# Moving the stationary weights of gate and up, their sums and the gathered rows to other places in SBUF

## The chip, the cores and the metric

The kernel runs on one core of one Trainium2 chip. The metric is the device time of one execution in microseconds (us). A few times are in nanoseconds (ns) and say so. The tensor names are those of the code. A "product" below is one TensorE matmul instruction with its own weight load; a "step" is the time from the start of one product to the start of the next.

## The reference

Two layers run one behind the other on 64 x 32 tokens of 512 values, in float32. Each adds to its input what a conditioning part and a feed-forward part make of it.

```
x = x + _L0_ffn_ref(_L0_cond_ref(x, ...), w1, w1_scale, w3, w3_scale, w2, w2_scale)   # silu(g) * u, INTER 1792
x = x + _L1_ffn_ref(_L1_cond_ref(x, W_gate, ..., lora_indices, 0), W, b)              # gate/up/down with LoRA, F 1376
...
g = linear_dsv3(xf, w1, w1_scale); u = linear_dsv3(xf, w3, w3_scale); y = linear_dsv3(silu(g) * u, w2, w2_scale)
...
gate = lora_add(x @ W_gate.T, x, A_gate, B_gate); up = lora_add(x @ W_up.T, x, A_up, B_up)
down = lora_add((silu(gate) * up) @ W_down.T, act, A_down, B_down)
```

The conditioning of layer 0 is a convolution with a state-space kernel and a mask by length. The last part is a product with weights of three levels, a bias and a gelu.

## The kernel before

Every float32 operand is kept as two float32r parts, `_hi` and `_lo`. `mm3` (L147 to L151) makes one exact product out of three TensorE products: weights hi with stream hi (L149), weights hi with stream lo (L150), weights lo with stream hi (L151). In the names of the profile the streamed (moving) operand stands first and the stationary weights second: `ps_g<-a_hi,gu_hi` streams `a_hi` past `gu_hi`.

The 2048 tokens are four tiles (`NT`) of 512. `a_hi` and `a_lo` hold the input of gate and up, `gu_hi` and `gu_lo` the weights of gate and up for two blocks `f` of 128 hidden values, `dn_hi` and `dn_lo` those of down, `h_hi` and `h_lo` the hidden values. The work goes in chunks of two blocks:

- Layer 0, chunks 0, 1 and 6 (`chunk`, L688): for each tile four groups of 12 products (gate and up of two blocks, `a` with `gu`), then 24 products of down (`h` streamed past `dn`). Chunk 0 has the convolution between its tiles (`a` with `toep`), chunk 1 makes the sums for what follows.
- Layer 0, chunks 2 to 5 (`seven_chunk`, L767): gate and up of two blocks and two tiles are made by seven products of half size in place of eight (`seven_products`, L733). Four of the seven stream `a`, three stream sums of inputs, `x_sum2` to `x_sum4`. The weights, partly sums too, are in `w7` (`w_hi` and `w_lo` in the profile). Each of the seven is six TensorE products.
- Between the layers (`pair`, L827): projections for LoRA, with rows gathered into `ar_raw` and split to `ar_hi`, `ar_lo`. Their results, through `tm`, are `t_hi` and `t_lo`.
- Layer 1, chunks 7 to 12 (`half_gate`, `half_up`, then the loop over `gate_up`, L851, and `down_part`, L874): gate and up as before, each with six products of 256 columns of LoRA behind them (`t` with `b_hi`, `b_lo`). In down the hidden values are the weights and `dn` is streamed. Then LoRA's hidden part (`h` with `ad_hi`, `ad_lo`). The rows for `b` and `ad` are gathered into `lr_raw` by GpSimd.
- The last chunk has the last feed-forward between its tiles (`product`, L991, in bf16: `raw` with `token_b`).

Places in SBUF follow from the order of the `sb(...)` calls: each tile lies behind the one before it, and a tile in a `with ExitStack()` of its own gives its room back, so the next ones share it. The five small tiles `ss, am, ra, cc, dq` (L202) stand between those that lie first (`t`, `a`, `dn`, `raw`, `s_act`, `h`) and the later ones (`toep`, `x_sum`, `w7`, `ar`, `lr_raw`, `b`, `ad`, `gu`).

Order around the change: the queue of SP loads `w_all` (L449, the weights of the last part, for one sum on VectorE, L1924) behind the last Toeplitz rows, then saves parts of `a` to DRAM (`kept`, L453). On ScalarE `half_b_split` (L1337) makes the first two `b_hi` of layer 1 out of `lr_raw` as soon as `ident_r` (L1334) is made.

```
pe.matmul(out_ap, st_hi, mv_hi, start=start, stop=False, skip_group_check=skip)
pe.matmul(out_ap, st_hi, mv_lo, start=False, stop=False, skip_group_check=skip)
return pe.matmul(out_ap, st_lo, mv_hi, start=False, stop=stop, skip_group_check=skip)
```

Of the kernel before, what the change touches and what calls it, by code (L numbers as in the profile page):

```python
# [53 lines left out]
def build(nc, x_t, par, d_row, length, idx, w0, sc0, w1, tab_a, tab_l, tab_bd, wq, bias, rowbase, out):  # L54
    with ExitStack() as top:
# [34 lines left out]
        with ExitStack() as same_place:  # L90
            scope[0] = same_place
            raw_r = sb("raw_r", [P, 2, 3, L], F32R)
            scope[0] = top
        raw = sb("raw", [P, 2, 3, L])
        with ExitStack() as state_space:
            scope[0] = state_space
            par_sb = sb("par_sb", [P, 4, HEADS])
            e3 = sb("e3", [P, 3, HEADS])
            sm = [sb(f"sm{i}", [P, HEADS]) for i in range(8)]
            nri = sb("nri", [P, 2, HEADS])  # L100
            wri = sb("wri", [P, 2, HEADS])
            prod = sb("prod", [P, 2, 2, HEADS])
            pin = sb("pin", [P, 9, HEADS])
            tmp = [sb(f"tmp{i}", [P, 9 * HEADS]) for i in range(4)]
            kint = sb("kint", [P, 9 * HEADS], I32)
            trig_small = (sb("sin1", [P, HEADS])[:], sb("sin2", [P, HEADS])[:])
        scope[0] = top
        with ExitStack() as four_outputs:
            scope[0] = four_outputs
            s_four = sb("s_four", [P, 4, TT])  # L110
# [3 lines left out]
        with ExitStack() as hidden_unrounded:  # L114
            scope[0] = hidden_unrounded
            h_f = sb("h_f", [P, 4, TT])
            scope[0] = top
        h_hi = sb("h_hi", [P, 2, TT], F32R)
        h_lo = sb("h_lo", [P, 2, TT], F32R)
# [85 lines left out]
        with ExitStack() as layer0:  # L205
            scope[0] = layer0
            cmask = sb("cmask", [P, KB, BATCH])
            toep_hi = sb("toep_hi", [P, HPT, L], F32R)
            toep_lo = sb("toep_lo", [P, HPT, L], F32R)
            with ExitStack() as lengths:  # L210
                scope[0] = lengths
                len_i = sb("len_i", [P, BATCH], I32)
                len_f = sb("len_f", [P, BATCH])
                pos = sb("pos", [P, KB, BATCH])
            scope[0] = layer0
            ytmp = sb("ytmp", [P, 2, 2, KB * BATCH])
            coef = [sb(f"coef{i}", [P, HEADS]) for i in range(2)]
            turns = sb("turns", [P, HEADS])
            pw = sb("pw", [P, 9, HEADS])
            k_f = sb("k_f", [NA, HPT, NB])  # L220
            drow = sb("drow", [1, HEADS])
            ixr = sb("ixr", [P, NG], I32)
            rowb = sb("rowb", [P, NG], I32)
            pow2 = sb("pow2", [P, 9])
            lgrid = sb("lgrid", [P, 64])
            shift = sb("shift", [P, 64])
            dm = sb("dm", [1, 2, HPT, NB])
            onehot = sb("onehot", [1, NA])
            zero = sb("zero", [HEADS, P])
            k_hi = sb("k_hi", [NA, 2, HPT, NB], F32R)  # L230
            k_lo = sb("k_lo", [NA, 2, HPT, NB], F32R)
            with ExitStack() as tables:
                scope[0] = tables
                theta = sb("theta", [P, HPT, 64])
                trig = sb("trig", [P, 2, HPT, 64])
                mag = sb("mag", [P, 2, HPT, NA + NB])
                S = sb("S", [P, 2, HPT, NA])
                S2 = sb("S2", [P, HPT, NA])
                Fm = sb("Fm", [P, 2, HPT, NB])
            scope[0] = layer0  # L240
            w_pad = sb("w_pad", [P, 304])
            w_all = sb("w_all", [P, KB * L])
        scope[0] = top
        with ExitStack() as sums_unrounded:
            scope[0] = sums_unrounded
            x_sum_hi_f, x_sum_lo_f = ([sb(f"x_sum{i}_{n}_f", [P, 2, 2, TT]) for i in (2, 3, 4)] for n in ("hi", "lo"))
            w7_f = [[sb(f"w7_{w}_{n}_f", [P, 7, 2 * P]) for n in ("hi", "lo")] for w in range(2)]
        scope[0] = top
        with ExitStack() as sums_of_blocks:
            scope[0] = sums_of_blocks  # L250
            x_sum_hi, x_sum_lo = ([sb(f"x_sum{i}_{n}", [P, 2, 2, TT], F32R) for i in (2, 3, 4)] for n in ("hi", "lo"))
            w7 = [[sb(f"w7_{w}_{n}", [P, 7, 2 * P], F32R) for n in ("hi", "lo")] for w in range(2)]
# [9 lines left out]
        with ExitStack() as projections:  # L262
            scope[0] = projections
            ar_raw = sb("ar_raw", [P, 2, 2 * L])
            ar_hi = sb("ar_hi", [P, 2, 2 * KB, P], F32R)
            ar_lo = sb("ar_lo", [P, 2, 2 * KB, P], F32R)
            tm = sb("tm", [P, 2, 2 * GT])
# [8 lines left out]
        lr_raw = sb("lr_raw", [P, 2, 6 * P])  # L276
        junk = sb("junk", [P, 2, L], BF16)

        b_hi = sb("b_hi", [P, 2, 2, 2 * P], F32R)
        ad_hi = sb("ad_hi", [P, 2, 2 * P], F32R)  # L280
        ad_lo = sb("ad_lo", [P, 2, 2 * P], F32R)
        b_lo = sb("b_lo", [P, 2, 2, 2 * P], F32R)
        td = sb("td", [P, TOK])
        gu_lo = sb("gu_lo", [P, 2, 2, KB, P], F32R)
        with ExitStack() as same_place:
            scope[0] = same_place
            v_f = sb("v_f", [P, 4, L])
            scope[0] = top
        gu_hi = sb("gu_hi", [P, 2, 2, KB, P], F32R)
# [86 lines left out]
        with nc.Block() as block:  # L376
            @block.sync
            def _(sp):
# [68 lines left out]
                sp.wait_ge(s_sf, 3 * NT)  # L447
                sp.wait_ge(s_kp, NT)
                sp.dma_start(w_all[:], wq.rearrange("p k n -> p (k n)")).then_inc(s_wall, 16)  # L449
                sp.wait_ge(s_ylo, 4 * NT)  # L450
# [633 lines left out]
            def _(act):  # L1084
# [250 lines left out]
                act.wait_ge(c_tp[0], NG // 2)  # L1335
# [7 lines left out]
                act.wait_ge(c_tp[1], NG // 2)  # L1343
# [947 lines left out]
```

## Time and profile before

| | us |
|---|---|
| median of 3 runs | 1131.47 (1130.99 to 1134.53) |
| the profiled execution, its own time | 1133.12 |
| its span | 1131.4 |
| TensorE busy with products | 1060.4 |
| VectorE busy | 618.2 |
| ScalarE busy | 335.6 |
| GpSimd busy | 106.3 |

The span goes from the first to the last instruction; the profiled execution's own time is 1.7 us longer, and 1.65 us over the median. Products are pipelined and each lasts longer than a step, so "busy" says that TensorE had work, not how fast it went. The pace is read from the starts. The mean granted clock over the span is 0.985 of full speed.

### The profile page before, as it was taken

The numbers are of one execution on the slowest core, as the hardware profiler recorded it, in microseconds if no ns is written. First come the engines' busy times: TensorE is split into PE (matmuls) and PEld (weight loads), VectorE is DVE, ScalarE is ACT, GpSimd is POOL, SyncE is SP. The second block draws the span as 40 slices with busy tenths as digits, with TensorE's granted clock in tenths as the row PEclk, the third lists the DMA queues.
The fourth block names the chain that finished last, engine by engine and source line by source line (L and its number), as shares of the span: only waits on it lengthen the run. The fifth ranks groups of instructions, "written<-read, shape, count | busy, mean of one in ns | idle before, by whom it ended". The sixth has DMA issues, their size and how long they took to land.

```text
span 1131.4 us, 13849 instructions
## 1 busy us (share of the span) xinstructions
PE 1060.4 (94%) x5416; PEld 882.2 (78%) x5416; DVE 618.2 (55%) x797; ACT 335.6 (30%) x539; POOL 106.3 (9%) x161
## 2 busy tenths in 40 slices
PE   1899999999999999999889999999999999998985
PEld 0788878778888888888778788888888888787863
DVE  8855388755746474534754533433433433555567
ACT  1522122333333332312431212212212212233544
POOL 4400000000000000000120101001001001111112
PEclk9999999999999999999999999999999999999989
DMA  3777210010101011210410211201201201221012
GB/s 104 240 243 245 76 56 1 1 56 1 56 0 56 0 56 37 79 53 1 151 52 21 84 28 56 84 28 56 83 28 56 83 28 56 83 57 47 28 56 84
DMA packets 27337, 73.78 MB, mean 65 GB/s; under 512 B 5346, under 2 KB 5538, under 8 KB 27170
## 3 DMA queue, kind: packets, MB, share of 16 engines
q1 hardware_dynamic: 21794, 49.65, 12.5%
q0 software_dynamic: 5504, 23.60, 7.0%
q8 instruction: 26, 0.43, 0.2%
q14 instruction: 13, 0.11, 0.0%
HBM read 66.79 MB, written 6.44 MB: 65 GB/s over the span
## 4 chain that ended last, share of the span: by engine, by line
PE 83%; DVE 10%; issue 3%; ACT 2%; DMA 2%; POOL 0%; DVEq 0%; ACTq 0%; POOLq 0%
PE ps_g L149 18%; PE ps_g L150 18%; PE ps_g L151 18%; PE ps_d L149 9%; PE ps_d L151 9%; PE ps_d L150 9%; DMA lr_raw<-in_tab_l,rows 2%; PE ps_g L1003 1%; PE ps_d L971 1%; PE ps_g L870 1%; DVE ar_lo L1934 1%; DVE acc L2073 1%; ACT a_hi L1296 1%; DVE tmp L1489 0%; DVE b_lo L1991 0%
## 5 line engine op out<-in xcount | busy, mean ns | idle before, releaser
L149 PE MATMUL ps_g<-a_hi,gu_hi 128*128 128x512 f32 x544 | 219.1, 403 | 4.1 <-DVE a_lo L1622 2.2
L151 PE MATMUL ps_g<-a_hi,gu_lo 128*128 128x512 f32 x544 | 216.0, 397 | 0.0
L150 PE MATMUL ps_g<-a_lo,gu_hi 128*128 128x512 f32 x544 | 216.0, 397 | 0.0
L149 PEld LDWEIGHTS ps_g<-a_hi,gu_hi 128*128 128x128 f32 x544 | 103.0, 189 | 26.0 <-DVE a_lo L1622 2.3
L1971 DVE TENSOR_TENSOR s_act<-s_act,ps_g 128x512 f32<-128x512 f32 x44 | 30.3, 688 | 169.5 <-PE ps_g L151 168.0
L151 PEld LDWEIGHTS ps_g<-a_hi,gu_lo 128*128 128x128 f32 x544 | 102.7, 189 | 25.1
L150 PEld LDWEIGHTS ps_g<-a_lo,gu_hi 128*128 128x128 f32 x544 | 103.0, 189 | 21.2
L1313 ACT ACTIVATE h_hi<-s_act 128x512 fp32r<-128x512 f32 x44 | 27.8, 631 | 156.1 <-DVE s_act L1971 156.1
L149 PE MATMUL ps_d<-dn_hi,h_hi 128*128 128x512 f32 x176 | 70.3, 399 | 1.9 <-DVE h_lo L1975 1.9
L362 POOL DMA_INDIRECT lr_raw<-in_tab_l,rows x40 | 38.2, 955 | 355.9 <-PE ps_g L870 330.9
L1307 ACT ACTIVATE s_act<-ps_g 128x512 f32<-128x512 f32 x44 | 26.3, 598 | 150.3 <-PE ps_g L151 150.3
L151 PE MATMUL ps_d<-dn_hi,h_lo 128*128 128x512 f32 x176 | 69.2, 393 | 0.0
L150 PE MATMUL ps_d<-dn_lo,h_hi 128*128 128x512 f32 x176 | 69.1, 393 | 0.0
L149 PE MATMUL ps_d<-h_hi,dn_hi 128*128 128x512 f32 x160 | 64.2, 401 | 4.0 <-issue 2.2
L151 PE MATMUL ps_d<-h_hi,dn_lo 128*128 128x512 f32 x160 | 63.2, 395 | 0.0
L150 PE MATMUL ps_d<-h_lo,dn_hi 128*128 128x512 f32 x160 | 62.9, 393 | 0.0
L362 POOL DMA_INDIRECT ar_raw<-in_tab_a,rows x8 | 7.7, 968 | 480.8 <-PE ps_d L151 398.4
L2048 DVE TENSOR_TENSOR x1b<-x1b,ps_d 128x2048 f32<-128x2048 f32 x16 | 36.6, 2287 | 28.9 <-PE ps_d L151 28.9
L149 PE MATMUL ps_g<-t_hi,b_hi 128*128 128x256 f32 x176 | 49.4, 281 | 1.3 <-DVE b_lo L1991 1.2
L150 PE MATMUL ps_g<-t_lo,b_hi 128*128 128x256 f32 x176 | 49.2, 280 | 0.0
L151 PE MATMUL ps_g<-t_hi,b_lo 128*128 128x256 f32 x176 | 49.2, 280 | 0.0
L1975 DVE TENSOR_TENSOR h_lo<-s_act,h_hi 128x512 fp32r<-128x512 f32 x44 | 30.5, 692 | 33.6 <-ACT h_hi L1313 33.6
(313 smaller groups left out, 2254.8 us busy)
## 6 DMA issues: line engine op xcount, KB each, us to landing
raw<-in_w SPq DMA_DIRECT2D x25, 768.0 KB, 5.7
toep_hi<-krev_hi SPq DMA_DIRECT2D x12, 512.0 KB, 5.7
toep_lo<-krev_lo SPq DMA_DIRECT2D x12, 512.0 KB, 6.9
acc<-in_x_t SPq DMA_DIRECT2D x4, 1024.0 KB, 11.1
out<-x1b SPq DMA_DIRECT2D x16, 256.0 KB, 2.0
toep_lo<-krev_hi SPq DMA_DIRECT2D x4, 512.0 KB, 6.0
w_all<-in_wq SPq DMA_DIRECT2D x1, 1024.0 KB, 8.1
kept_hi<-a_hi SPq DMA_DIRECT2D x2, 512.0 KB, 3.9
```

The costliest lines, as they stand in the source:

```text
L149: pe.matmul(out_ap, st_hi, mv_hi, start=start, stop=False, skip_group_check=skip)
L150: pe.matmul(out_ap, st_hi, mv_lo, start=False, stop=False, skip_group_check=skip)
L151: return pe.matmul(out_ap, st_lo, mv_hi, start=False, stop=stop, skip_group_check=skip)
L362: return pool.indirect_dma_start(out=dst, out_offset=None, in_=table, in_offset=bass.IndirectOffsetOnAxis(ap=group, axis=0))
L870: last = pe.transpose(bank[:, (2 * f + g) * P:(2 * f + g + 1) * P], lr_raw[:, g, (4 + f) * P:(5 + f) * P], ident_f[:])
L971: last = pe.matmul(ps_d[:, s % 4, k * P:(k + 1) * P], a[:, k, rows_s], ident_r[:], start=(a is a_hi and k == 0), stop=(a is a_lo), skip_gr ...
L1003: last = pe.matmul(y_bank(s), q_t(t)[:, s % 4 // 2, at:at + P], w_q[:, k], start=(k == 0), stop=(k == KB - 1))
L1307: act.activation(s_act[:, f], ps_gu[G_BANK[f]], ACT.Silu).then_inc(s_silu[f], 1)
L1313: act.activation(h_hi[:, f], s_act[:, f], ACT.Copy).then_inc(s_hh[f], 1)
L1971: dve.tensor_tensor(s_act[:, f], s_act[:, f], ps_gu[U_BANK[f]], ALU.mult).then_inc(s_mul[f], 1)
L1975: dve.tensor_tensor(h_lo[:, f], s_act[:, f], h_hi[:, f].bitcast(F32), ALU.subtract).then_inc(s_hl[f], 1)
L2048: dve.tensor_tensor(zt, zt, ps_d[:], ALU.add).then_inc(s_ev, 1)
```

## The change

No product, no vector instruction and no transfer is added, removed or put at another place in the order of its engine. The tiles lie elsewhere, and three waits differ.

```
+            with ExitStack() as lengths:
+                scope[0] = lengths
+                len_i = sb("len_i", [P, BATCH], I32)
+                len_f = sb("len_f", [P, BATCH])
+                pos = sb("pos", [P, KB, BATCH])
+            scope[0] = state_space
+            ytmp = sb("ytmp", [P, 2, 2, KB * BATCH])
+            dm = sb("dm", [1, 2, HPT, NB])
+            k_hi = sb("k_hi", [NA, 2, HPT, NB], F32R)
+            k_lo = sb("k_lo", [NA, 2, HPT, NB], F32R)
...
+        with ExitStack() as hidden_unrounded:
+            scope[0] = hidden_unrounded
+            h_f = sb("h_f", [P, 4, TT])
+            scope[0] = top
+        h_hi = sb("h_hi", [P, 2, TT], F32R)
+        h_lo = sb("h_lo", [P, 2, TT], F32R)
+        with ExitStack() as all_weights:
+            scope[0] = all_weights
+            w_all = sb("w_all", [P, KB * L])
+        with ExitStack() as weights_unrounded:
+            scope[0] = weights_unrounded
+            w7_f = [[sb(f"w7_{w}_{n}_f", [P, 7, 2 * P]) for n in ("hi", "lo")] for w in range(2)]
+        with ExitStack() as weight_sums:
+            scope[0] = weight_sums
+            w7 = [[sb(f"w7_{w}_{n}", [P, 7, 2 * P], F32R) for n in ("hi", "lo")] for w in range(2)]
+        with ExitStack() as projections:
+            scope[0] = projections
+            ar_raw = sb("ar_raw", [P, 2, 2 * L])
+            tm = sb("tm", [P, 2, 2 * GT])
+        scope[0] = top
+        lr_raw = sb("lr_raw", [P, 2, 6 * P])
+        junk = sb("junk", [P, 2, L], BF16)
+
+        b_hi = sb("b_hi", [P, 2, 2, 2 * P], F32R)
+        gu_lo = sb("gu_lo", [P, 2, 2, KB, P], F32R)
+        with ExitStack() as same_place:
+            scope[0] = same_place
+            v_f = sb("v_f", [P, 4, L])
+            scope[0] = top
+        gu_hi = sb("gu_hi", [P, 2, 2, KB, P], F32R)
+        with ExitStack() as same_place:
+            scope[0] = same_place
+            raw_r = sb("raw_r", [P, 2, 3, L], F32R)
+            scope[0] = top
+        raw = sb("raw", [P, 2, 3, L])
...
-                sp.wait_ge(s_sf, 3 * NT)
-                sp.wait_ge(s_kp, NT)
+                sp.wait_ge(s_ylo, 4 * NT)
                 sp.dma_start(w_all[:], wq.rearrange("p k n -> p (k n)")).then_inc(s_wall, 16)
-                sp.wait_ge(s_ylo, 4 * NT)
...
-                act.wait_ge(c_tp[0], NG // 2)
+                act.wait_ge(c_tl[0], NG // 2)
...
-                act.wait_ge(c_tp[1], NG // 2)
+                act.wait_ge(c_tl[1], NG // 2)
```

The same tiles are taken out at their old places. The places in the two built programs, as first byte of a partition, and what is left over a multiple of 128 bytes:

| tiles | before | left | after | left |
|---|---|---|---|---|
| `t_hi`, `t_lo` | 8320, 24704 | 0 | the same | 0 |
| `a_hi`, `a_lo` | 41088, 73856 | 0 | the same | 0 |
| `dn_hi`, `dn_lo` | 106624, 110720 | 0 | the same | 0 |
| `h_hi`, `h_lo` | 135296, 139392 | 0 | 114816, 118912 | 0 |
| `raw` | 114816 | 0 | 151680 | 0 |
| `gu_lo`, `gu_hi` | 208992, 217184 | 96 | 135296, 143488 | 0 |
| `w7` (four tiles) | 196704 to 225375 | 96 | 123008 to 151679 | 0 |
| `x_sum` (six tiles) | 147552 to 196703 | 96 | 176224 to 225375 | 96 |
| `b_hi` | 188512 | 96 | 131200 | 0 |
| `b_lo`, `ad_hi`, `ad_lo` | 196704, 192608, 194656 | 96 | 208992, 213088, 215136 | 96 |
| `lr_raw`, `ar_raw` | 180320 | 96 | 123008 | 0 |
| `tm` | 204896 | 96 | 131200 | 0 |
| `w_all` | 196704 | 96 | 123008 | 0 |

Each of the four `w7` tiles has 7168 bytes, each `x_sum` tile 8192, each half `f` of a `gu` tile 4096.

On the queue of SP, around the load of `w_all` behind the last Toeplitz rows, before:

```order
L418 DMA toep_hi<-krev_hi 128x2x512 [waits s_conv]
L418 DMA toep_lo<-krev_lo 128x2x512
L449 DMA w_all<-in_wq 128x2048 [waits s_kp,s_sf]
L453 DMA kept_hi<-a_hi 256x1x512 [waits s_ylo]
L453 DMA kept_lo<-a_lo 256x1x512
```

and now:

```order
L427 DMA toep_hi<-krev_hi 128x2x512 [waits s_conv]
L427 DMA toep_lo<-krev_lo 128x2x512
L457 DMA w_all<-in_wq 128x2048 [waits s_ylo]
L460 DMA kept_hi<-a_hi 256x1x512
L460 DMA kept_lo<-a_lo 256x1x512
```

The load stands at the same place of the queue; the wait for the last split of the convolution (`s_ylo`) now stands ahead of it and not behind it.

On ScalarE, where layer 1 begins (`r_lh`: gathered rows have landed; `c_tp`: TensorE is done with a projection; `c_tl`: VectorE has made `t_lo` out of `tm`), before:

```order
L1292 ACTIVATE t_hi<-tm 128x2x256 [waits c_tm1]
L1334 ACTIVATE ident_r<-ident_f 128x128 [waits s_id]
L1340 ACTIVATE b_hi<-lr_raw 128x512 [waits r_lh0,c_tp0]
L1340 ACTIVATE b_hi<-lr_raw 128x512 [waits r_lh1,c_tp1]
L1307 ACTIVATE s_act<-ps_g 128x512 [waits s_hl1,s_g1]
```

and now:

```order
L1299 ACTIVATE t_hi<-tm 128x2x256 [waits c_tm1]
L1341 ACTIVATE ident_r<-ident_f 128x128 [waits s_id]
L1347 ACTIVATE b_hi<-lr_raw 128x512 [waits r_lh0,c_tl0]
L1347 ACTIVATE b_hi<-lr_raw 128x512 [waits r_lh1,c_tl1]
L1314 ACTIVATE s_act<-ps_g 128x512 [waits s_hl1,s_g1]
```

`b_hi` now lies where `tm` was, and both splits wait until `tm` has been read for the last time.

## Rows read from the trace of the kernel before

**Rows 1.** The page, part 1: busy time by engine.
```profile
PE 1060.4 (94%) x5416; PEld 882.2 (78%) x5416; DVE 618.2 (55%) x797; ACT 335.6 (30%) x539; POOL 106.3 (9%) x161
```
**Rows 2.** Windows by stage: start:end, length, busy us (instructions) by engine, PEclk, DMA share, GB/s.
```profile
166.00:230.00 64.00, 60.03 (x251) 47.50 (x249) 52.47 (x56) 20.49 (x30) 0.00 (x0) 0.98 0.00 1
306.00:474.00 168.00, 168.00 (x729) 136.22 (x728) 96.12 (x119) 57.35 (x94) 0.00 (x0) 1.00 0.09 31
632.00:970.00 338.00, 338.00 (x1779) 288.25 (x1778) 134.07 (x160) 76.16 (x128) 31.53 (x36) 1.00 0.17 54
970.00:1132.00 162.00, 137.24 (x750) 109.48 (x749) 95.51 (x145) 63.99 (x112) 27.41 (x25) 0.94 0.20 62
```
**Rows 3.** Timeline of PE: first and last of 48 gate and up products.
```profile
473.41 0.39 PE L149 MATMUL ps_g<-a_hi,gu_hi 128*128 128x512 f32 x1
...
484.37 0.39 PE L151 MATMUL ps_g<-a_hi,gu_lo 128*128 128x512 f32 x1
```
**Rows 4.** Timeline of PE: first and last of the 24 down products behind them.
```profile
484.60 0.39 PE L149 MATMUL ps_d<-h_hi,dn_hi 128*128 128x512 f32 x1
...
489.81 0.40 PE L151 MATMUL ps_d<-h_hi,dn_lo 128*128 128x512 f32 x1
```
**Rows 5.** Timeline of PE, layer 1: last LoRA product, first and last of 24 down products.
```profile
642.58 0.28 PE L151 MATMUL ps_g<-t_hi,b_lo 128*128 128x256 f32 x1
642.70 0.40 PE L149 MATMUL ps_d<-dn_hi,h_hi 128*128 128x512 f32 x1
...
647.92 0.40 PE L151 MATMUL ps_d<-dn_hi,h_lo 128*128 128x512 f32 x1
```
**Rows 6.** Groups by line and form: weight loads (PEld) of up and of down.
```profile
L149 PEld LDWEIGHTS ps_g<-a_hi,gu_hi 128*128 128x128 f32 x544 | 103.0, 189 | 26.0 <-DVE a_lo L1622 2.3 <-issue 1.6 <-DVE s_act L1971 1.0
L149 PEld LDWEIGHTS ps_d<-dn_hi,h_hi 128*128 128x128 f32 x176 | 33.5, 190 | 9.1 <-DVE h_lo L1975 2.2 <-DVE x1b L2085 0.3 <-issue 0.3
```
**Rows 7.** Timeline of PE, seven products: first, last of 12; first, last of 6; a change-over.
```profile
239.09 0.40 PE L149 MATMUL ps_d<-a_hi,w_hi 128*128 128x512 f32 x1
...
241.66 0.40 PE L151 MATMUL ps_d<-a_hi,w_lo 128*128 128x512 f32 x1
241.90 0.40 PE L149 MATMUL ps_d<-x_sum_hi,w_hi 128*128 128x512 f32 x1
...
243.06 0.40 PE L151 MATMUL ps_d<-x_sum_hi,w_lo 128*128 128x512 f32 x1
...
248.63 0.40 PE L151 MATMUL ps_d<-x_sum_hi,w_lo 128*128 128x512 f32 x1
248.87 0.39 PE L149 MATMUL ps_g<-h_hi,dn_hi 128*128 128x512 f32 x1
```
**Rows 8.** Timeline of PE, last part: first and last of 8 bf16 products.
```profile
1079.04 0.39 PE L1003 MATMUL ps_g<-raw,token_b 128*128 128x512 bf16 x1
...
1080.56 0.38 PE L1003 MATMUL ps_g<-raw,token_b 128*128 128x512 bf16 x1
```
**Rows 9.** Groups by line and form, PE: a third of each kind; lines 149 to 151 alike.
```profile
L149 PE MATMUL ps_g<-a_hi,gu_hi 128*128 128x512 f32 x544 | 219.1, 403 | 4.1 <-DVE a_lo L1622 2.2 <-issue 1.1 <-DVE s_act L1971 0.8
L149 PE MATMUL ps_g<-t_hi,b_hi 128*128 128x256 f32 x176 | 49.4, 281 | 1.3 <-DVE b_lo L1991 1.2
L149 PE MATMUL ps_g<-a_hi,w_hi 128*128 128x512 f32 x64 | 25.6, 401 | 0.0
```
**Rows 10.** Timeline of SP's queue, VectorE and ScalarE: the load, its reader, the splits.
```profile
103.19 0.43 SPq L449 DMA_DIRECT2D w_all<-in_wq  x1
131.88 0.59 SPq L453 DMA_DIRECT2D kept_hi<-a_hi  x1
160.96 2.28 DVE L1924 TENSOR_REDUCE wsum<-w_all 128x1 f32<-128x2048 f32 x1
583.18 0.69 DVE L1948 TENSOR_TENSOR t_lo<-tm,t_hi 128x512 fp32r<-128x512 f32 x1 [0.70 <-ACT t_hi L1292]
583.25 1.14 ACT L1340 ACTIVATE b_hi<-lr_raw 128x512 fp32r<-128x512 f32 x2
```

More of the change, by code:

```diff
@@ L89, in build @@
         dn_lo = sb("dn_lo", [P, 2, L], F32R)
[L90 to L94, printed above, removed]
         with ExitStack() as state_space:
@@ L113, in build @@
         qb = sb("qb", [P, 2, 2 * L], BF16)
[L114 to L119, printed above, removed]
+        scope[0] = top
         lmask = sb("lmask", [P, GT])
@@ L209, in build @@
             toep_lo = sb("toep_lo", [P, HPT, L], F32R)
[L210 to L216, printed above, removed]
             coef = [sb(f"coef{i}", [P, HEADS]) for i in range(2)]
@@ L226, in build @@
             shift = sb("shift", [P, 64])
-            dm = sb("dm", [1, 2, HPT, NB])
             onehot = sb("onehot", [1, NA])
             zero = sb("zero", [HEADS, P])
-            k_hi = sb("k_hi", [NA, 2, HPT, NB], F32R)
-            k_lo = sb("k_lo", [NA, 2, HPT, NB], F32R)
             with ExitStack() as tables:
@@ L240, in build @@
             scope[0] = layer0
-            w_pad = sb("w_pad", [P, 304])
-            w_all = sb("w_all", [P, KB * L])
         scope[0] = top
@@ L246, in build @@
             x_sum_hi_f, x_sum_lo_f = ([sb(f"x_sum{i}_{n}_f", [P, 2, 2, TT]) for i in (2, 3, 4)] for n in ("hi", "lo"))
-            w7_f = [[sb(f"w7_{w}_{n}_f", [P, 7, 2 * P]) for n in ("hi", "lo")] for w in range(2)]
         scope[0] = top
@@ L251, in build @@
             x_sum_hi, x_sum_lo = ([sb(f"x_sum{i}_{n}", [P, 2, 2, TT], F32R) for i in (2, 3, 4)] for n in ("hi", "lo"))
-            w7 = [[sb(f"w7_{w}_{n}", [P, 7, 2 * P], F32R) for n in ("hi", "lo")] for w in range(2)]
         scope[0] = top
@@ L263, in build @@
             scope[0] = projections
-            ar_raw = sb("ar_raw", [P, 2, 2 * L])
             ar_hi = sb("ar_hi", [P, 2, 2 * KB, P], F32R)
             ar_lo = sb("ar_lo", [P, 2, 2 * KB, P], F32R)
-            tm = sb("tm", [P, 2, 2 * GT])
         t_bank = [b.rearrange("p (a n) -> p a n", a=2) for b in (ps_t[:], ps_gu[2])]
@@ L275, in build @@
         scope[0] = top
-        lr_raw = sb("lr_raw", [P, 2, 6 * P])
-        junk = sb("junk", [P, 2, L], BF16)
-        b_hi = sb("b_hi", [P, 2, 2, 2 * P], F32R)
+        b_lo = sb("b_lo", [P, 2, 2, 2 * P], F32R)
         ad_hi = sb("ad_hi", [P, 2, 2 * P], F32R)
         ad_lo = sb("ad_lo", [P, 2, 2 * P], F32R)
-        b_lo = sb("b_lo", [P, 2, 2, 2 * P], F32R)
         td = sb("td", [P, TOK])
[L284 to L289, printed above, removed]
         CL = NC0 + NC1 - 1
```

## The prediction

> **What bounds the kernel now.** The page comes first: TensorE is busy for 94% of the span, VectorE for 55% [rows 1]. The windows by stage then tell where TensorE is the bound. From 306 to 474 (seven products) and from 632 to 970 (layer 1) it is busy all of the time at a granted clock of 1.00, which is the upper of its two levels, 2.4 GHz [rows 2]. A faster vector engine is worth nothing there; only fewer products, or a shorter step from one to the next, shorten these stretches. From 166 to 230 and after 970 TensorE also idles [rows 2].
>
> So the step is what to read, and the timeline of TensorE gives it from the starts. 48 products of gate and up run from 473.41 to 484.37: 10.96 us over 47 steps, 233.2 ns each [rows 3]. The 24 down products right behind them run from 484.60 to 489.81: 5.21 over 23, 226.5 ns [rows 4]. In layer 1, where the hidden values are the weights, 24 down products take 5.22 over 23, 227.0 ns [rows 5]. These are the same instructions in size, type and clock: 128 x 128 weights, 512 columns, float32r. The weight loads themselves last equally long, 189 and 190 ns [rows 6]. What differs is which tiles are streamed and loaded.
>
> The seven products help to tell which. `a` past `w7` steps at 2.57 / 11 = 233.6 ns, `x_sum` past `w7` at 1.16 / 5 = 232 ns, and the change-over from a streamed `x_sum` to the load of `dn_hi` takes 0.24 us, although `dn` with `h` is the quick pair elsewhere [rows 7]. The change-over from `a` with `gu` to `dn` takes 0.23 (484.37 to 484.60) [rows 3, 4]. Set beside the table of places this gives a pattern: quick where the streamed tile and the next weights both start at a multiple of 128 bytes (`h` and `dn`, either way round), slow where one does and the other lies 96 bytes past one (`a` with `gu`, `a` with `w7`, `x_sum` before `dn`), in between or slow where both lie 96 past (`x_sum` with `w7`). That the remainder is the cause is an inference: the tiles at 96 are also those that lie above 147,552 bytes. The change moves both things, so its effect on `gu` and `w7` comes out near the same by either reading.
>
> **The change part by part.** Nothing is added or removed on any engine; `gu`, `w7` and `b_hi` come to multiples of 128, `x_sum`, `b_lo` and `ad` stay at 96, higher up.
>
> 1. Gate and up. There are 544 triples, 1632 products [rows 9]. No row shows `a` with `gu` at the new places. Bounds: no gain at all (233.2 stays), or the quickest 512-column step of the trace, the bf16 products, 1.52 us over 7 steps = 217 ns [rows 8]. The nearest row is the down product with both tiles at a multiple of 128, 227 ns. I take that: 1632 x 6.2 ns = 10.1 us less (bounds 0 and 26).
> 2. `a` past `w7`: 64 triples in `ps_g` [rows 9] and as many in `ps_d`, 384 products, 233.6 to 227: 2.5 us less (bounds 0 and 6).
> 3. `x_sum` past `w7`: 288 products (three of seven, six TensorE products each, in 16 calls). Now both are at 96, then only `x_sum`. Bounds: 227 (1.4 us less) and the 0.24 of the change-over (2.3 us more) [rows 7]. The nearest row is a mixed pair, `a` with `w7`; I take 234, 0.6 us more.
> 4. LoRA with 256 columns, 528 products [rows 9]: two of three load `b_hi`, which comes to a multiple of 128. The step from `t_hi` into the load of `h_hi`, both at multiples of 128, is 0.12 us (642.58 to 642.70) [rows 5], where half of the quick 227 ns would be 0.11. That row shows no gain and I take 0; half of the gain of 512 columns, 3 ns on 352 steps, would be 1.1 us less.
> 5. What is saved but not kept. From 166 to 230 VectorE is busy 52.5 of 64 us with sums and TensorE waits for it for some 4 us [rows 2]: of chunk 1's 192 steps the gain (1.2 us) goes into longer waits. After 970 TensorE is busy 137 of 162 us [rows 2], and I keep half of the last chunk's 1.2. The first 48 steps, while the start-up chain runs, give 0.3 more to lose. Together 2.1 us.
> 6. `w_all` is issued once `s_ylo` is there. Before, the load went out at 103.19, and the wait behind it ended at 131.88; the sum that reads it starts at 160.96 [rows 10]. A later start by 28.7 us leaves 29 us to the reader, so nothing. The four saves behind it start behind one transfer of 1 MB; their reader is ScalarE in chunk 1, past 166. Cover gone, the price would be VectorE's wait at 161 and through it the first hidden values of chunk 1.
> 7. `c_tl` in place of `c_tp`: `t_lo` ends at 583.18 + 0.69 = 583.87, and the second `b_hi` would have begun at 583.25 + 0.57 = 583.82 [rows 10]. It waits 0.05 us, and behind it on ScalarE stands the silu, which waits for twelve products of TensorE anyway: 0.
>
> Sum: -10.1 - 2.5 + 0.6 + 2.1 = -9.9 us. Against the profiled execution's own 1133.1 that is 1123.2; the median of the runs lies 1.65 lower, so 1131.5 - 9.9 = **1121.6 us**.
>
> **The rivals.**
> - *Places do not matter* (chance 0.13): the 6 ns belong to something else that goes with the tiles, say the stride from `a_hi` to `a_lo` (32 KB against 4 KB for `h`). Then 1131.5. For it: the weight loads last equally long [rows 6]. Against it: in `x_sum` before `dn` and in `a` before `dn` the weights are the same and the steps differ, 0.24 and 0.23, though a rounding of 10 ns is all that parts them. The Trainium skill speaks for this rival ("TensorE: Matmul & The Clock Gate", Step-by-step: what each phase is for): streaming and weight load have independent read ports, so loading the next weights takes nothing from the running product. By that rule the sum would be 0. The trace does not contradict the ports, but it shows steps of 227 and 233 ns that the rule does not tell apart.
> - *Only part of the new places are quick* (0.17): what counts is nearness or a border, not the remainder. `h_lo`, quick, ends at 143,488; `x_sum`, slow beside `dn`, begins at 147,552. With a border there, half of `gu_hi` and a third of the second `w7` stay slow: about 6 us less, 1125. If only weights within some 60 KB of their stream are quick, hardly more than the `lo` third gains: 3.4 + 1.3 - 1.3 = 3.4 us less, 1128. Against nearness: `x_sum`, which lies within 80 KB of `w7`, steps at 232 and `a`, 90 to 180 KB off, at 233.6 [rows 7]. Against the border nothing in these rows speaks.
> - *The new pairs are slow pairs* (0.06): streamed and loaded tiles disturb each other by pairs, and 0.24 us, the change-overs into and out of `x_sum` [rows 7], is what `a` with `gu` at its new place gets. 2016 steps x 7 ns = 13.7 us more, 1145. It decides against the change from a mean step of 235 ns on (3.4 us over 2016 steps). Against it: the one quick pair in layer 0 lies on both sides of the new places.
>
> **How the numbers follow.** A measurement here can tell 0.3%, 3.4 us, from no change. My forecast has 0.64; with its bounds it runs from 1117.5 (nothing of term 5 lost, terms 3 and 4 at their best ends) to 1124. To hold 8 in 10 the range takes in most of the second rival: 1117.5 to 1129. Faster: 0.64 and 0.16 of the second rival, 0.80. Within 0.3%: the first rival and what is left of the second, 0.14. Slower: 0.06.
>
> **What would show it.** In the profile after, 48 products of gate and up in 10.7 us in place of 10.96, and 12 of `a` past `w7` in 2.50 in place of 2.57, with down unchanged; the stretch of layer 1 that now lies from 632 to 970 shorter by some 5 us (768 gate and up products x 6.2 ns). If `gu_lo` alone is quick, one step of three shrinks. If `gu` stays at 233 the pattern of places was a coincidence. If the steps shrink and the time does not, the idle time of TensorE from 151 to 230 and after 970 has grown, and the vector engine's sums are the next bound. The load of `w_all` should land before 145, with no idle time ahead of its sum.

## The result, and the profile after

| | before | after |
|---|---|---|
| median, measured together | 1134.51 us (9 runs) | 1126.41 us (9 runs, 1120.74 to 1129.16) |
| ratio, with its 95% interval | | 0.9939 (0.9916 to 0.9961) |
| the profiled execution, its own time / its span | 1133.12 / 1131.4 | 1125.63 / 1123.9 |

The change makes the kernel faster by 0.6%: 8.1 us between the medians, 4.4 to 9.5 us by the interval. The forecast was 9.9 us, a ratio of 0.9913, just past the interval's better end: its direction and its place (the steps of TensorE) were right, its size was 1.8 us too large.

The page's busy time and the windows by stage of the changed kernel (columns as in [rows 1, 2]). The first row answers to [rows 1], the others to [rows 2]:

```profile
PE 1049.8 (93%) x5412; PEld 881.8 (78%) x5416; DVE 619.3 (55%) x797; ACT 335.7 (30%) x539; POOL 106.5 (9%) x161
```

```profile
166.00:230.00 64.00, 59.12 (x252) 47.30 (x251) 52.84 (x56) 21.32 (x31) 0.00 (x0) 0.98 0.00 1
306.00:474.00 168.00, 168.00 (x731) 136.72 (x730) 97.19 (x119) 57.06 (x94) 1.16 (x1) 1.00 0.09 31
632.00:970.00 338.00, 338.00 (x1799) 291.49 (x1798) 134.58 (x163) 76.27 (x128) 33.40 (x38) 1.00 0.18 56
970.00:1124.00 154.00, 129.51 (x718) 104.24 (x720) 92.94 (x139) 63.41 (x111) 25.50 (x23) 0.95 0.19 62
```

VectorE has as much to do as before. In the 338 us of layer 1 TensorE is as full as before and starts 1799 products where it started 1779; the clock is 1.00 in both. (Four matmul records of 5416 are missing here, near the end, and 1 to 2 us of the smaller busy time with them.) So the pace changed, and the timeline of TensorE shows where: 48 gate and up products and the 24 of down behind them, which answer to [rows 3, 4]; then in layer 1 24 of down ([rows 5]) and 12 of gate and up; then `a` past `w7` (12), `x_sum` past `w7` (6) and `a` past `w7` (6), which answer to [rows 7].

```profile
471.72 0.39 PE L184 MATMUL ps_g<-a_hi,gu_hi 128*128 128x512 f32 x1
...
482.40 0.39 PE L186 MATMUL ps_g<-a_hi,gu_lo 128*128 128x512 f32 x1
482.62 0.39 PE L184 MATMUL ps_d<-h_hi,dn_hi 128*128 128x512 f32 x1
...
487.84 0.39 PE L186 MATMUL ps_d<-h_hi,dn_lo 128*128 128x512 f32 x1
...
640.41 0.40 PE L184 MATMUL ps_d<-dn_hi,h_hi 128*128 128x512 f32 x1
...
645.64 0.40 PE L186 MATMUL ps_d<-dn_hi,h_lo 128*128 128x512 f32 x1
...
650.72 0.40 PE L184 MATMUL ps_g<-a_hi,gu_hi 128*128 128x512 f32 x1
...
653.22 0.39 PE L186 MATMUL ps_g<-a_hi,gu_lo 128*128 128x512 f32 x1
```

```profile
238.25 0.39 PE L184 MATMUL ps_d<-a_hi,w_hi 128*128 128x512 f32 x1
...
240.77 0.39 PE L186 MATMUL ps_d<-a_hi,w_lo 128*128 128x512 f32 x1
241.00 0.40 PE L184 MATMUL ps_d<-x_sum_hi,w_hi 128*128 128x512 f32 x1
...
242.16 0.40 PE L186 MATMUL ps_d<-x_sum_hi,w_lo 128*128 128x512 f32 x1
242.40 0.39 PE L184 MATMUL ps_d<-a_hi,w_hi 128*128 128x512 f32 x1
...
243.56 0.39 PE L186 MATMUL ps_d<-a_hi,w_lo 128*128 128x512 f32 x1
```

Gate and up: 10.68 us over 47 steps, 227 ns, where it was 233. Down is unchanged: 5.22 and 5.23 over 23 in the two layers, 227 ns. `a` past `w7` is less simple: 2.52 us over 11 steps, 229 ns, in the twelve, but 1.16 over 5, 232 ns, in the six. `x_sum` past `w7` is at 1.16 over 5.

Over the whole kernel, from the starts of all products (steps under 262 ns, for 256 columns under 150 ns, so nearly without waits and without stretches of the lower clock):

```
pair                    mean step before -> after     products    in all
a with gu               233.1 -> 227.8 ns             1632        -8.7 us
a with w7               233.5 -> 229.5                 384        -1.5
x_sum with w7           231.2 -> 233.7                 288        +0.7
t with b (256 columns)  117.3 -> 117.4                 528         0
h with ad (256 columns) 116.9 -> 116.6                 264        -0.1
```

So the steps shorten by some 9.5 us in all. How much of this the kernel keeps is seen from the start of the same product in both profiles. A second profile of the changed kernel, from a later run (10), stands beside the first:

```
product                                     before   after (1st, 2nd profile)
chunk 0, gate and up of its second tile      80.50   +0.40   +0.38
chunk 1, near its first gate and up         153.62   -0.60   -0.62
end of chunk 1 (into chunk 2)               226.70   -0.91   -0.88
end of the seven products (into chunk 6)    496.12   -2.16   -2.03
end of chunk 6                              540.40   -2.96   -2.82
projections                                 574.18   -2.80   -2.14
layer 1, chunk 8                            653.06   -2.34   -2.68
end of chunk 11                             969.84   -5.78   -6.12
last chunk                                 1035.66   -6.20   -6.48
towards the end                            1109.68   -7.48  -13.34
```

The last line of this table can't be read as the change's doing. The windows from 1070 to 1095, of the first and of the second profile:

```profile
1070.00:1095.00 25.00, 20.44 (x91) 15.41 (x90) 16.78 (x23) 11.87 (x22) 5.65 (x5) 0.80 0.19 64
```

```profile
1070.00:1095.00 25.00, 18.81 (x116) 14.51 (x115) 21.07 (x25) 13.60 (x24) 5.69 (x5) 1.00 0.19 64
```

The granted clock was 0.80 in one execution and 1.00 in the other of the same kernel, and the second gained 4.6 us there on the first.

### The profile page after: what moved, and what is told of

The parts are those of the page before. It is cut to its first block, busy times and chain, and to the rows that moved or that the text cites. A ratio compares the mean times of both kernels' runs of the same rounds, so it can differ in the third digit from the quotient of the medians.

```text
span 1123.9 us, 13844 instructions
## 1 busy us (share of the span) xinstructions
PE 1049.8 (93%) x5412; PEld 881.8 (78%) x5416; DVE 619.3 (55%) x797; ACT 335.7 (30%) x539; POOL 106.5 (9%) x161
## 4 chain that ended last, share of the span: by engine, by line
PE 83%; DVE 9%; issue 3%; ACT 2%; DMA 2%; POOL 0%; DVEq 0%; ACTq 0%; POOLq 0%
PE ps_g L184 18%; PE ps_g L185 18%; PE ps_g L186 17%; PE ps_d L184 9%; PE ps_d L185 9%; PE ps_d L186 9%; DMA lr_raw<-in_tab_l,rows 1%; PE ps_d L978 1%; PE ps_g L1010 1%; PE ps_g L877 1%; DVE ar_lo L1941 1%; DVE acc L2080 1%; ACT a_hi L1303 1%; DVE tmp L1496 1%; DMA toep_lo<-krev_hi 0%
## 5 line engine op out<-in xcount | busy, mean ns | idle before, releaser
L184 PE MATMUL ps_g<-a_hi,gu_hi 128*128 128x512 f32 x544 | 216.8, 398 | 4.1 <-DVE a_lo L1629 2.2
L185 PE MATMUL ps_g<-a_lo,gu_hi 128*128 128x512 f32 x544 | 213.4, 392 | 0.0
L186 PE MATMUL ps_g<-a_hi,gu_lo 128*128 128x512 f32 x544 | 212.9, 391 | 0.0
L371 POOL DMA_INDIRECT ar_raw<-in_tab_a,rows x8 | 8.1, 1012 | 476.5 <-PE ps_d L186 395.6
```

The source lines that it names most:

```text
L371: return pool.indirect_dma_start(out=dst, out_offset=None, in_=table, in_offset=bass.IndirectOffsetOnAxis(ap=group, axis=0))
```

## The experiments

Two theories stood against each other at first. R: what is left of the start over 128 bytes decides, as the prediction took it. P: the place decides (a border near 144 KB, or the distance to the stream). Twelve runs were made. All ratios are to the kernel before, measured beside it.

**1. The old places, shifted by 32 bytes.**

```
         ss, am, ra, cc, dq = (sb(n, [P, NSUB]) for n in ("ss", "am", "ra", "cc", "dq"))
+        pad = sb("pad", [P, 8])
```

> The kernel before with 32 bytes inserted behind the five small tiles (ss to dq), so that x_sum, w7, gu, b, ad, ar and toep all start at a multiple of 128 bytes but stay at their old high places, 147,584 to 225,407, in their old order. Theory R (the remainder of the start over 128 decides): 48 gate and up products in 10.65 us in place of 10.96, 12 of a past w7 in 2.50 in place of 2.57, x_sum past w7 at 227 ns and the change-over from x_sum to dn at 227 too. 1632 x 6.4 + 384 x 6.5 + 288 x 4.5 = 14.2 us less work on TensorE, of which some 2 to 3 are not kept: a ratio of 0.989 to 0.991 to the kernel before, below the changed kernel's 0.994. Theory P (the place decides: a border near 144 KB, or the distance to a and h): the steps stay at 233 and 232 ns and the ratio between 0.998 and 1.002.

Measured: 0.9922 (0.9895 to 0.9948). Timeline of TensorE, the 48 of gate and up, and `x_sum` past `w7`:

```profile
241.01 0.39 PE L149 MATMUL ps_d<-x_sum_hi,w_hi 128*128 128x512 f32 x1
...
242.14 0.39 PE L151 MATMUL ps_d<-x_sum_hi,w_lo 128*128 128x512 f32 x1
...
468.79 0.39 PE L149 MATMUL ps_g<-a_hi,gu_hi 128*128 128x512 f32 x1
...
479.47 0.39 PE L151 MATMUL ps_g<-a_hi,gu_lo 128*128 128x512 f32 x1
```

10.68 us over 47 steps, 227 ns, at places of 209 to 225 KB, and 1.13 over 5, 226 ns, for `x_sum`. Thirty-two bytes and one line give what the whole move gave. Theory P falls, and with it the rival that only part of the new places are quick.

**2. The new places, shifted back to 96.**

```
         h_lo = sb("h_lo", [P, 2, TT], F32R)
+        pad0 = sb("pad0", [P, 24])
...
         gu_hi = sb("gu_hi", [P, 2, 2, KB, P], F32R)
+        pad1 = sb("pad1", [P, 8])
```

> The changed kernel with 96 bytes inserted behind h_lo and 32 behind gu_hi: gu, w7, b_hi lie within 128 bytes of the changed kernel's low places but start 96 past a multiple of 128, as before; everything else keeps its remainder. Theory R: gate and up back at 233 ns (48 in 10.96 us), a past w7 at 233.5, x_sum past w7 (both at 96) at 232, and the time of the kernel before, ratio 0.998 to 1.002. Theory P: 227 ns and the changed kernel's ratio of 0.994.

Measured: 1.0016 (0.9989 to 1.0044). The 48 of gate and up:

```profile
474.81 0.39 PE L186 MATMUL ps_g<-a_hi,gu_hi 128*128 128x512 f32 x1
...
485.81 0.39 PE L188 MATMUL ps_g<-a_hi,gu_lo 128*128 128x512 f32 x1
```

11.00 us, 234 ns. The low places alone are worth nothing.

**3. All late tiles at a multiple of 128.** The same line as in 1, put into the changed kernel: `x_sum`, `b_lo`, `ad`, `ar` and `toep` come to multiples of 128 too.

> The changed kernel with 32 bytes inserted behind the five small tiles, so that x_sum, b_lo, ad, ar and toep start at a multiple of 128 as well; gu, w7, b_hi as in the changed kernel. Theory R: x_sum past w7 goes from 233.5 to 227 ns (288 products, 1.9 us), the change-over from x_sum to a and to dn from 235 to 227, the one from dn to ad from 235 to 227 as well; 2 to 3 us below the changed kernel, ratio 0.991 to 0.992 to the kernel before, and no worse than the kernel before with 32 bytes. Theory P: x_sum past w7 stays at 233.5 and the ratio at the changed kernel's 0.994.

Measured: 0.9916 (0.9884 to 0.9948). `x_sum` past `w7` came to 227 ns and so did all of `a` past `w7`, also the runs of six, though neither `a` nor `w7` had moved. But layer 1 gained less than in the changed kernel: the table under 8 shows why.

**4. The waits alone.** The changed waits in the kernel before, all tiles at their old places.

```
-                sp.wait_ge(s_sf, 3 * NT)
-                sp.wait_ge(s_kp, NT)
-                sp.dma_start(w_all[:], wq.rearrange("p k n -> p (k n)")).then_inc(s_wall, 16)
                 sp.wait_ge(s_ylo, 4 * NT)
+                sp.dma_start(w_all[:], wq.rearrange("p k n -> p (k n)")).then_inc(s_wall, 16)
...
-                act.wait_ge(c_tp[0], NG // 2)
+                act.wait_ge(c_tl[0], NG // 2)
...
-                act.wait_ge(c_tp[1], NG // 2)
+                act.wait_ge(c_tl[1], NG // 2)
```

> The kernel before with all tiles at their old places and only the changed waits: w_all is loaded behind s_ylo, and the two b_hi wait for c_tl in place of c_tp. The prediction's terms 6 and 7 put both at nothing: the load lands before 145 with no idle time of VectorE ahead of its sum, the ratio is 0.998 to 1.002. Rival: the waits are where the changed kernel lost some of the gain that its steps should have brought (9.9 forecast, about 8 measured): then this kernel is 1 to 2.5 us slower than before, and idle time stands on VectorE at the sum near 161 or on ScalarE at the first b_hi.

Measured: 0.9985 (0.9956 to 1.0013). Timeline of SP's queue and VectorE:

```profile
131.94 0.35 SPq L448 DMA_DIRECT2D w_all<-in_wq  x1
...
161.01 2.28 DVE L1922 TENSOR_REDUCE wsum<-w_all 128x1 f32<-128x2048 f32 x1
```

The load goes out 28.8 us later and lands 6.5 us after its issue; the sum starts at 161.01, before at 160.96 [rows 10]. The two splits of `b_hi` take 1.28 us in place of 1.14, and ScalarE still idles 2.13 us behind them for TensorE (2.27 before). The rival falls: neither wait shows a price, and the interval leaves at most 1.5 us. In this one profile chunk 8 does begin 1.74 us later than before, but not at these two places: 0.7 arose ahead of 555, with a granted clock of 0.50 from 545 to 550 where it was 0.69, and 1.2 from 625 to 630, with 0.66 where it was 1.00.

**5. Remainders of 32 and 64.**

```
         b_hi = sb("b_hi", [P, 2, 2, 2 * P], F32R)
+        pad0 = sb("pad0", [P, 8])
         gu_lo = sb("gu_lo", [P, 2, 2, KB, P], F32R)
+        pad1 = sb("pad1", [P, 8])
...
         gu_hi = sb("gu_hi", [P, 2, 2, KB, P], F32R)
+        pad2 = sb("pad2", [P, 16])
```

> The changed kernel with gu_lo 32 bytes and gu_hi 64 bytes past a multiple of 128 (a, dn, h, w7 as in the changed kernel). One step of three now loads gu_lo, two of three load gu_hi, so each remainder is read from its own steps. Theory R128 (only a multiple of 128 is quick): all three steps at 232 to 235 ns, 48 products in 10.9 to 11.0 us, time near the kernel before. Theory R64 (a multiple of 64 is enough): the steps into gu_hi at 227, those into gu_lo at 232 to 235, 48 products in 10.75 us. Theory R32 (96 is a special case): both at 227 and 10.65 us.

Measured: 1132.78 us (one execution). 48 of gate and up:

```profile
474.96 0.39 PE L187 MATMUL ps_g<-a_hi,gu_hi 128*128 128x512 f32 x1
...
486.01 0.40 PE L189 MATMUL ps_g<-a_hi,gu_lo 128*128 128x512 f32 x1
```

11.05 us, 235 ns; the other three 48 of the chunk took 231 ns a step. In these three the step out of `gu_lo` into `gu_hi` took 226 ns, the step between the two products with `gu_hi` 236 and the one into `gu_lo` 232. So each remainder has slow steps, though not at every place in the group of three. R128 holds, R64 and R32 fall.

**6. Everything at 96.** This asks whether zero is special.

```
         acc = sb("acc", [P, KB, TOK])
+        pad0 = sb("pad0", [P, 24])
...
         ss, am, ra, cc, dq = (sb(n, [P, NSUB]) for n in ("ss", "am", "ra", "cc", "dq"))
+        pad1 = sb("pad1", [P, 8])
```

> The changed kernel with 96 bytes inserted between acc and a_hi and 32 behind the small tiles: a, dn, h, w7, gu, b_hi, x_sum, b_lo, ad, ar and toep all start 96 past a multiple of 128; t and token_b stay at 0. Theory M (each operand away from a multiple of 128 costs something of its own): gate and up at 230 to 232 ns, as x_sum with w7 had before, and down, quick in all kernels so far, at 230 to 232 too; gate and up 1632 x -2 ns, a with w7 384 x -2, down 1200 x +4 ns, so 0 to 2 us over the kernel before, ratio 0.999 to 1.003. Theory S (streamed tile and weights must only have the same remainder): 227 everywhere and the time of the changed kernel with all at 0, ratio about 0.992.

Measured: 0.9948 (0.9919 to 0.9978). `x_sum` past `w7`, and the 48:

```profile
240.86 0.39 PE L185 MATMUL ps_d<-x_sum_hi,w_hi 128*128 128x512 f32 x1
...
241.99 0.39 PE L187 MATMUL ps_d<-x_sum_hi,w_lo 128*128 128x512 f32 x1
...
468.68 0.39 PE L185 MATMUL ps_g<-a_hi,gu_hi 128*128 128x512 f32 x1
...
479.33 0.39 PE L187 MATMUL ps_g<-a_hi,gu_lo 128*128 128x512 f32 x1
```

1.13 us over 5 and 10.65 over 47: 227 ns with not one of these tiles at a multiple of 128. M falls, S holds: for the quick step the streamed tile and the weights must start at the *same* remainder. The prediction's "multiple of 128" was one case of it.

**7. Only `gu_hi` at 96.** Pads of 128, 96 and 32 bytes ahead of `gu_lo`, ahead of `gu_hi` and behind it.

> The changed kernel with gu_lo at a multiple of 256 and gu_hi 96 past one (as it was before the change, though at a low place). Theory N (the step pays by the weights that are loaded during it): of each three products the step into gu_lo is at 227 ns and the two into gu_hi at 234, 48 products in 10.85 us. Theory W (the weights that are in use while a product streams count, not those that are loaded): the step behind a product with gu_lo in use is at 227, the two behind gu_hi at 234, so the quick step is the third of each three and not the second. Time 2.5 to 4 us over the changed kernel either way.

Measured: 1133.51 us (one execution); gate and up at 231 ns (10.86 us over 47), and within the three products 229.7 ns into `gu_lo`, 230.1 and 233.8 into `gu_hi`. That is what neither theory said, and run 9 shows that the run could not decide: `gu_lo` lay at a multiple of 256 and `a` 128 past one, so `gu_lo` did not match `a` either.

**8. Only `x_sum` moved.** One `[P, 8]` pad ahead of `x_sum` in each of its two scopes (`sums_unrounded`, `sums_of_blocks`); `b_lo`, `ad`, `ar` and `toep` stay at 96.

> The changed kernel with only x_sum moved by 32 bytes, to a multiple of 128; b_lo, ad and ar stay at 96. In the runs with these at 0 as well the seven products gained 3 us and LoRA's 256-column steps gave 1 us of it back (120 ns in place of 117 to 119). So x_sum past w7 at 227 and LoRA as in the changed kernel: the stretch of the seven products 3 us shorter than the changed kernel's, layer 1 as there, 3 us less in all, ratio 0.990 to 0.992 to the kernel before. Rival: LoRA's steps vary for another cause, and this kernel is no quicker in layer 1 than the one with all at 0.

Measured: 0.9917 (0.9894 to 0.9940). The same six products of `a` past `w7` as above:

```profile
241.82 0.39 PE L184 MATMUL ps_d<-a_hi,w_hi 128*128 128x512 f32 x1
...
242.95 0.39 PE L186 MATMUL ps_d<-a_hi,w_lo 128*128 128x512 f32 x1
```

1.13 us where the changed kernel has 1.16, with `a` and `w7` at exactly its places. What moved was the neighbour in time, `x_sum`. The steps by their position in a run show how (means in ns over all runs of the kind; the last step goes into the next run):

```
before:  x_sum past w7, 6, behind a          232 234 229 233 230 229
after:   a past w7, 6, behind x_sum          230 236 228 233 231 227
after:   a past w7, 12, behind x_sum         230 236 228 232 231 227 226 227 227 226 227 227
after:   a past gu, 12, behind h with ad     233 235 228 232 230 227 227 227 227 227 227 227
run 8:   a past w7, 6, behind x_sum          227 227 227 227 227 227
```

A run of a matching pair that comes behind a mismatched one, or behind products of 256 columns, needs up to five steps until it is at 227. Six products hardly get there. These are not the only starts of such a stretch: in the changed kernel and in run 8, four of the eight groups of twelve `a` past `w7` that come right behind down, a matching pair at 227 ns, begin with the same uneven steps (236, 228, 232, 231, then 227 ns at 258.88). What sets them off is not shown. The same counting in layer 1 (from 653 to 969 in the kernel before; mean step in ns, number of steps) gives values that repeat between kernels with the same places:

```
                          a with gu (694)   t with b (354)   h with ad (180)
before, and run 4         233.1             117.3, 117.4     116.9
after, runs 8, 10 to 12   228.3             117.4            116.5 to 116.6
run 1 and run 3           229.0             118.8            119.4
run 6                     230.0             119.5            119.4
run 2                     233.9             117.7            117.3
run 9                     233.1             119.7            116.9
```

In runs 1 and 3, where `b_lo` and `ad` match their stream as well, 256-column products become slower by 1.4 and 2.8 ns a step, and the gate and up behind them by 0.7: 0.5 + 0.5 + 0.5 = 1.5 us of layer 1. This was not foreseen in 1 and 3, and it was the reason for run 8. For `h` with `ad` the match goes with the slower step in all three runs that have it (1, 3 and 6). For `t` with `b` it does not decide: in run 6 `t` and `b` lie 96 bytes apart over 256 and step at 119.5, in run 2 they lie 96 apart too and step at 117.7, and in run 9 `b_hi` lies 128 apart and the step is 119.7. What does decide there stays open.

**9. A shift by 128 bytes.** `[P, 32]` behind `h_lo` and behind `gu_hi`.

> The changed kernel with gu, w7 and b_hi 128 bytes higher: still multiples of 128, but a starts 128 past a multiple of 256 and these now at a multiple of 256. The runs so far had equal remainders over 256 wherever they had equal remainders over 128. Theory 128 (equal remainder over 128 is enough): 48 gate and up products in 10.65 us and a past w7 as in the changed kernel, 227 ns once settled. Theory 256: 233 to 235 ns, 48 in 10.96 us. The mixed kernel (gu_lo at a multiple of 256, gu_hi 96 past) had 229 to 230 ns in two steps of three, which fits 128 if slow steps delay the next ones.

Measured: 1138.76 us (one execution). The 48:

```profile
475.48 0.40 PE L186 MATMUL ps_g<-a_hi,gu_hi 128*128 128x512 f32 x1
...
486.39 0.39 PE L188 MATMUL ps_g<-a_hi,gu_lo 128*128 128x512 f32 x1
```

10.91 us, 232 ns, although `a` and `gu` both start at multiples of 128. Theory 128 falls.

**10 and 11. The changed kernel, and the one of run 8, once more side by side.**

> The changed kernel once more, on the chip and beside the runs of the kernel before that the next one shares. Expected 0.992 to 0.996 to the kernel before.

> The changed kernel with only x_sum moved by 32 bytes, once more, beside the changed kernel. Its profile had the seven products 3 us shorter and nothing else changed, so 2.5 to 3.5 us below the changed kernel's median and 0.3 points of ratio below it, 0.989 to 0.993. Rival: the gain of the steps is taken back by the waits ahead of the projections, which are gathered at their own pace: then no more than 1 us below.

Measured: the changed kernel 0.9929 (0.9904 to 0.9954), median 1124.56; with `x_sum` moved 0.9931 (0.9908 to 0.9955), median 1124.67. By the profiles the seven products were quicker as expected: the 48 of chunk 6 begin 3.53 us earlier, 0.34 of it from the start-up. In the time nothing of it is left to see. The windows tell of one place; the changed kernel first, then the one with `x_sum` moved:

```profile
990.00:1040.00 50.00, 45.95 (x257) 38.59 (x256) 26.98 (x38) 17.67 (x32) 8.32 (x8) 0.97 0.18 53
```

```profile
990.00:1040.00 50.00, 45.86 (x246) 38.07 (x245) 28.50 (x39) 19.13 (x36) 8.01 (x8) 0.93 0.19 53
```

In the last chunk the granted clock is lower for longer behind a wait, and the lead shrinks by 1.8 us. From 1005 to 1012 it was 0.76 in both profiles of the kernel with `x_sum` moved (runs 8 and 11) and 1.00 in both of the changed kernel; whether the move brings this about is not shown. The rival that was named, the waits ahead of the projections, took little: between the end of chunk 6 and chunk 8 the lead over the changed kernel went from 3.56 to 3.19. By the two profiles 1.5 us should remain at the end; the two intervals, each 5 us wide, can't show or exclude it. The expectation failed: run 11 was not the 2.5 to 3.5 us faster kernel, and which of the two is better stays open.

**12. A shift by 256 bytes.** `[P, 64]` behind `h_lo`.

> The changed kernel with gu, w7, b_hi and all behind them 256 bytes higher: a starts at 128 over a multiple of 512, these now at 384, equal over 256 and unequal over 512. A shift by 128 bytes had made the steps slow (230 to 240 ns). Theory 256 (equal remainder over 256 is what counts): 227 ns once settled, 48 gate and up in 10.65 us and the changed kernel's time, ratio 0.992 to 0.996. Theory 512: slow steps of 232 to 235 ns and the time of the kernel before or worse, 0.998 to 1.006.

Measured: 0.9975 (0.9942 to 1.0008), median 1127.27. The 48:

```profile
472.11 0.39 PE L185 MATMUL ps_g<-a_hi,gu_hi 128*128 128x512 f32 x1
...
482.79 0.39 PE L187 MATMUL ps_g<-a_hi,gu_lo 128*128 128x512 f32 x1
```

10.68 us, 227 ns, and every pair of the table of layer 1 as in the changed kernel: a shift by 256 bytes changes nothing in the steps, where one by 128 did. The ratio alone would not have shown it; its interval reaches from the changed kernel's gain to none.

## Why the prediction came out as it did

**What bounds the kernel** was right: TensorE's step. The forecast 48 in 10.7 us were 10.68, down stayed at 227.

**The time.** 1126.41 lies 4.8 us over the forecast of 1121.6. Of these, 3.0 are the kernel before, which came out at 1134.51 in these runs where the forecast had started from 1131.5; the change accounts for the other 1.8. The forecast's lower end was added up wrongly: nothing lost, with terms 3 and 4 at their best ends, gives 1131.5 - 10.1 - 2.5 - 1.4 - 1.1 = 1116.4 and not 1117.5. Nothing hangs on it here.

**The pattern of places** was right for the change and wrong as a rule. The places differed between before and after in two ways, and the inference from the remainder was the right one of the two (runs 1 and 2). But what counts, for products of 512 columns, is that the streamed tile and the weights loaded beside it start at the same remainder over 256 bytes (runs 6, 9, 12), not that each starts at a multiple of 128. That the new `gu` and `w7` matched `a` over 256 and not only over 128 was luck: run 9 has the same multiples of 128 and is slow. "In between or slow where both lie 96 past" was read from `x_sum` with `w7` before, a matching pair of six products that never settled between mismatched ones (runs 6 and 8). Why the chip does this stays open: the weight loads last as long as before (189 and 190 ns [rows 6], 189 and 191 after), so the rows show when the next product starts later, not what holds it.

**Term 1** (gate and up, -10.1) measured -8.7. The step that failed is "the nearest row is the down product, 227 ns", taken for all 1632: that row is of settled runs. In layer 1 the groups of twelve stand behind LoRA or transposes and take two to five steps to settle, 228.3 on the mean. From chunk 8 to the end of chunk 11 the kernel became 3.4 us shorter, where some 5 had been named for the window of layer 1. **Term 2** (`a` past `w7`, -2.5) measured -1.5 for the same reason: in the rows above a run of six took 232 a step and one of twelve 229, between runs of `x_sum` that the change had made a mismatch. **Term 3** (+0.6) measured +0.7. **Term 4** (LoRA, 0) measured 0; but its bounds lacked the other sign, which runs 1 and 3 showed.

**Term 5** (2.1 not kept) is about right in size, and a place was missing from it. The sizes that follow are estimates: numbers of products times the 5.3 ns of the table above, beside the starts of the same products. Up to 1035.66 the steps are worth some 9.2 us, and 6.2 and 6.5 were kept, so 3.0 and 2.7 were not. Chunk 1 has 192 products of gate and up, 1.0 us, and its stretch became 0.3 shorter (-0.60 to -0.91). From the end of chunk 11 to 1035.66 some 0.4 of 0.7 was kept. The start-up gave 0.4 away, but that differs by more than this from execution to execution. The place that was not on the list lies between the end of chunk 6 and chunk 8, the projections and the first chunk of layer 1: the 156 products of gate and up in it are worth 0.8 us, and the lead did not grow but fell by 0.6 in the first profile and by 0.1 in the second. The waits of TensorE by what it waited for, the changed kernel's first profile and then its second:

```profile
PE ps_g L184 <- DVE ar_lo L1941: 6.9, 6, 2.1
```

```profile
PE ps_g L184 <- DVE ar_lo L1941: 5.0, 6, 1.8
```

(in total, times, longest). Before it was 5.7 in this view. The granted clock differs there too:

```
window        before   after (1st, 2nd profile)
540 to 550    0.83     1.00    0.66
620 to 630    1.00     0.83    1.00
```

The first profile had the higher clock ahead of the wait and then waited longer, and it lost 1.0 us between 620 and 630, at the lower clock. The second had the lower clock ahead of the wait and waited less. How much of the 1.4 and 0.9 us that were not kept here is the change's and how much the clock's is not shown.

From 1035.66 to 1109.68 the first profile gained 1.3 us more, where the remaining steps are worth 0.3: from 1029 to 1063 its granted clock was 0.95 and that of the kernel before 0.90. So the 7.5 us between the profiled executions hold about 1 us of the clock. By the medians 8.1 of the 9.5 us were kept, with an interval of 4.4 to 9.5. That the forecast came within 1.8 us is in part luck: its steps (-12.0 for terms 1 to 3) were 2.5 too large, its loss by the medians 0.7 too large, and the two offset each other.

**Terms 6 and 7** held: run 4, and in the changed kernel itself (timeline of SP's queue, VectorE and ScalarE; it answers to [rows 10]):

```profile
131.66 0.35 SPq L457 DMA_DIRECT2D w_all<-in_wq  x1
...
160.42 2.28 DVE L1931 TENSOR_REDUCE wsum<-w_all 128x1 f32<-128x2048 f32 x1
...
580.40 0.69 DVE L1955 TENSOR_TENSOR t_lo<-tm,t_hi 128x512 fp32r<-128x512 f32 x1 [0.69 <-ACT t_hi L1299]
580.48 1.29 ACT L1347 ACTIVATE b_hi<-lr_raw 128x512 fp32r<-128x512 f32 x2
```

The load lands at 138.2 (6.5 us after its issue), and the two splits of `b_hi` last 1.29 from the first's start to the second's end where they lasted 1.14.

**The rivals.** Places do matter (runs 1 and 2), so the rule of the Trainium skill that stood behind the first rival ("TensorE: Matmul & The Clock Gate", Step-by-step: what each phase is for) does not carry to the step: with the operands of one instruction at other starts, and nothing else changed, it is 227 or 234 ns. The second rival, nearness or a border, fell with run 1. The third, new pairs that disturb each other, was right in that it is a matter of pairs. It did not strike `a`, since `a`, `gu` and `w7` all came to 128 over 256; it struck `x_sum` with `w7`, which matched before and no longer do (term 3).

## What to carry to other kernels

Where TensorE is the bound, read its step from the starts of neighbouring products, pair by pair, and compare pairs of one size and clock; for 512 columns of float32r, give streamed tiles and weights the same start over 256 bytes, which may take one pad of 32 bytes and no move at all. Price a step by its run's length: a run of six behind a mismatched one is not at the settled pace, so one mismatched tile slows its neighbours too. A gain of 3 us of steps need not reach the end, and where runs of one kernel differ by more than it, the steps tell what the times can't.

## What was not expected of the hardware

- The equal remainder: with 512 columns, differences of 96, 128 and 224 (-32) bytes between the starts of weights and stream, and of 32 and 64 side by side in the same group of three products, gave 231 to 235 ns a step on the mean; differences of 0 and 256 gave 227 once settled.
- Settling over up to five products (230, 236, 228, 233, 231, then 227 ns).
- With 256 columns the rule does not hold: `h` with `ad` took 119.4 ns where the two match and 116.5 to 117.4 where they don't, and `t` with `b` took 118.8 where both parts of `b` match and 117.0 to 119.7 where one or both don't.
- The clock from 1070 to 1095, at 0.80 or 1.00 in two executions of the changed kernel: 4.6 us, more than half of what the change is worth.
